# Last attention: the score products of a tile ahead of the value products of the tile before

## The chip, the cores and the metric

The kernel runs on one core of a Trainium2 chip. The metric is the device time of one execution in microseconds (us). Before the change the median of three runs was 1890.3 us (1888.55 to 1895.66).

## What is computed

Four layers, each an attention block and a feed-forward block behind gates, run over 1024 tokens (16 sequences of 64, 256 features) and a context of the same size. The change lies in the attention of the last layer, in which queries of every tile go through layer norms, through attention over the tile's own tokens and through attention over the context. Cut to its core:

```python
ln_out = _ln(hidden_states, ln_w, ln_b)
q = _ln(_fp8_linear(ln_out, wq, ...).reshape(b, s, g, hpg, d), qln_w, qln_b)
k = _ln(_fp8_linear(ln_out, wk, ...).reshape(b, s, g, d), kln_w, kln_b)
v = _fp8_linear(ln_out, wv, ...).reshape(b, s, g, d)
core = _gqa(q, k, v)              # softmax(q k^T * scale) v
...
qx = _ln(_fp8_linear(ln_out, wqx, ...), qxln_w, qxln_b)
kx, vx = split(cond @ w_kv_x.T);  kx = _ln(kx, kxln_w, kxln_b)
xout = _gqa(qx, kx, vx)
cat = concatenate([core, xout])
return _div_clamp_fp8(cat, proj_smooth) @ wproj.T * (proj_in_scale * proj_w_scale)
```

## The kernel before

Each layer is a stage, and each stage is written out by hand for five engines: PE (TensorE), ACT (ScalarE), DVE (VectorE), POOL (GpSimd) and SP (the queue that issues the loads). Engines work in order, and semaphores tie them together. The stage of the last attention is `attn3`. Its work is cut into 4 units of 8 tiles, 32 tiles in all. A tile is 128 tokens (two sequences) and one unit is 8 of the 16 heads of either the context attention ("crossed", the first and the third unit) or the self attention (the second and the fourth).

A software pipeline runs over the turns `i` of a loop on every engine. In one turn PE does, in this order: four projections of tile i (`project`: two for queries, keys, values; L1809 in a crossed unit and L1814), the output product of tile i-4 (`output`, L1865), the first transpose of tile i-1 (`turn`, the keys, L1823), the transposes of the probabilities of tile i-2 (`turn_probs`, L1841), two more transposes of tile i-1 (the queries), the values of tile i-2 (`values`: probabilities times v, L1852) and the scores of tile i-1 (`scores`: queries times keys, L1832).

These are the waits that matter around the change:

- `scores(n)` waits until ACT has stored all three transposes of its tile (`stored`, 3n+3; `store`, L1906) and until the DVE has read the scores before (`exp_go`).
- `values(n)` waits until ACT has stored the transposed probabilities (`pt_stored`; `store_probs`, L1916), until v is evacuated, and until ACT has read the result before (`y_ready`).
- `project` has two PSUM banks that it shares with `output` (`free_ring`): each use waits until the use two places before it has been evacuated by ACT (`evacuated`; `evacuate`, L1897), or added by the DVE for an output.
- The last transpose of a tile waits until the first one, the keys, is stored by ACT.

ACT's turn is: the first evacuation of tile i, the exp of tile i-2 (`exps`, L1911, which waits for `less_max` of the DVE, L2066 and L2067), the other three evacuations, in some turns the preparation of weights and of inputs (`high_part`, L1944 and L1948; `scale_x`, L1954), the store of the keys, `store_probs`, two stores of queries, and `scale_out` of tile i-2 (L1924, eight instructions), which waits for the values (`o_ready`). The DVE's turn is `less_max`, the statistics of the evacuated tile (L2046), `normalise_probs` (L2073 to L2075), `spread`, `add_out` (L2089) and `quantise` (L2083 and L2019 to L2022), which waits for `scale_out` of an earlier turn; in seven turns the DVE also makes quantised inputs (`take`). POOL's turn is `normalise` (L1997 and L2001) and the lower part of a weight (L1992).

Of the kernel before, what the change touches and what calls it, by code (L numbers as in the profile page):

```python
# [1190 lines left out]
def wait(eng, sem, value):  # L1191

    if not isinstance(value, int) or value > 0:
        eng.wait_ge(sem, value)
# [482 lines left out]
def attn3(c, before):  # L1677
# [3 lines left out]
    with ExitStack() as st:  # L1681
# [57 lines left out]
        def live(n):  # L1739
            return 0 <= n < NS  # L1740
# [10 lines left out]
        def slot(n, j):  # L1751

            return 3 * (n % 2) + j
# [13 lines left out]
        with nc.Block() as block:  # L1767
# [10 lines left out]
            def _(pe):  # L1778
# [10 lines left out]
                def project(n, j):  # L1789
                    x, t, cross = n // 8, n % 8, crossed(n)  # L1790
                    bank = free_ring(("P", n, j))
                    tile = slice(t * P, t * P + P)
                    if j < 2:
                        if t == 0:
                            pe.wait_ge(lo_done, number[x, f"q{j}"] + 1)
                        if j == 0 and n in (0, 4, 8, 12):
                            pe.wait_ge(x_ready, {0: 1, 4: 2, 8: 5, 12: 8}[n])
                        s, w_ = (3 if cross else 0), weights.wq[:, x % 2, :, :, 512 * j:512 * j + 512]
                    else:
                        w_ = weights.wk if j == 2 else weights.wv  # L1800
                        s = j - 1
                        if t == 0:
                            if cross:
                                pe.wait_ge(weights.kv_in, 32 * (x // 2 + 1))
                            else:
                                pe.wait_ge(lo_done, number[x, "kv"[j - 2]] + 1)
                    if j >= 2 and cross:
                        for k in range(KC):
                            last = nc.tensor.matmul(ps[:, bank, :], c.ctxT[:, k, tile], weights.kv[:, j - 2, k, :],  # L1809
                                                    start=k == 0, stop=k == KC - 1)  # L1810
                    else:
                        for k in range(KC):
                            for low in range(2):
                                last = nc.tensor.matmul(ps[:, bank, :], xq[:, XQ[s], k, tile], w_[:, low, k, :],  # L1814
                                                        start=k == 0 and low == 0, stop=k == KC - 1 and low == 1)
                    last.then_inc(proj_ready, 1)

                def turn(n, j):
                    m = 3 * n + j
                    pe.wait_ge(norm_ready, m + 1)  # L1820
                    wait(pe, stored, m - 1)
                    for h in range(4):
                        last = nc.tensor.transpose(ps[:, 2 + m % 2, h * P:(h + 1) * P],  # L1823
                                                   qs[:, slot(n, j), h * HD:(h + 1) * HD], c.ident[:])
                    last.then_inc(turned, 1)

                def scores(n):
                    pe.wait_ge(stored, 3 * n + 3)
                    wait(pe, exp_go, n)
                    for pair in range(4):  # L1830
                        for r in range(2):
                            last = nc.tensor.matmul(ps[:, 4, (pair * 2 + r) * 64:(pair * 2 + r + 1) * 64],  # L1832
                                                    qT[:, r, 2 * pair:2 * pair + 2, :], kT[:, pair, r * 64:(r + 1) * 64],
                                                    start=True, stop=True)
                    last.then_inc(s_ready, 1)

                def turn_probs(n):
                    pe.wait_ge(probs_ready, n + 1)
                    wait(pe, pt_stored, n)
                    for pair in range(4):  # L1840
                        last = nc.tensor.transpose(ps[:, 5, pair * P:(pair + 1) * P], probs[:, pair * P:(pair + 1) * P],  # L1841
                                                   c.ident[:])
                    last.then_inc(pt_turned, 1)

                def values(n):
                    pe.wait_ge(pt_stored, n + 1)
                    pe.wait_ge(evacuated, 4 * n + 4)
                    wait(pe, y_ready, 2 * n)
                    for pair in range(4):
                        for r in range(2):  # L1850
                            rows = slice(64 * r, 64 * r + 64)
                            last = nc.tensor.matmul(ps[:, 6 + r, pair * P:(pair + 1) * P],  # L1852
                                                    v[rows, n % 3, pair * HD:(pair + 1) * HD], probsT[rows, pair, :],
                                                    start=True, stop=True)
                    last.then_inc(o_ready, 1)

                def output(n):
                    x = n // 8
                    bank = free_ring(("F", n, 0))
                    pe.wait_ge(a_ready, n + 1)  # L1860
                    if n % 8 == 0:
                        pe.wait_ge(lo_done, number[x, "p1"] + 1)
                    for h in range(8):
                        for low in range(2):
                            last = nc.tensor.matmul(ps[:, bank, 0:HID], attnT[:, h, :], weights.wp[:, x % 2, low, h, :],  # L1865
                                                    start=h == 0 and low == 0, stop=h == 7 and low == 1)
                    last.then_inc(f_ready, 1)

                for i in range(NS + 4):
                    if live(i):  # L1870
                        for j in range(4):
                            project(i, j)
                    if live(i - 4):
                        output(i - 4)
                    if live(i - 1):
                        turn(i - 1, 0)
                    if live(i - 2):
                        turn_probs(i - 2)
                    if live(i - 1):
                        turn(i - 1, 1)  # L1880
                        turn(i - 1, 2)
                    if live(i - 2):
                        values(i - 2)
                    if live(i - 1):
                        scores(i - 1)

            @block.scalar
            def _(act):
# [850 lines left out]
```

## Time and profile before

| | before |
|---|---|
| median of three runs | 1890.3 us |
| the profiled execution | 1894.22 us |
| its span, first to last instruction | 1892.5 us |
| PE busy in the span | 1439.3 us (76%) |
| DVE, ACT, POOL busy | 1048.9, 717.4, 559.7 us |
| the last attention stage, first projection to last output product | 1250.6 to 1680 us |
| mean granted TensorE clock | 0.843 |

Busy time is the time in which an engine works on an instruction. A granted clock of 1.00 is TensorE's upper level, 2.4 GHz, and 0.50 its lower level, 1.2 GHz. In a timeline a line holds one instruction or several of a kind in a row; the bracket at its end tells how long the engine had been idle and which engine, tile and line released it.

### The profile page before, as it was taken

Reading aid. Unit: us, or ns where it says so; the run is one execution under the profiler, and the core shown is the slowest. Engines: PE = TensorE matmul, PEld = TensorE weight load, DVE = VectorE, ACT = ScalarE, POOL = GpSimd, SP = SyncE. Lnnn points to the kernel's source line nnn. Section 1 sums busy time; section 2 is a strip of 40 time slices with the busy share of each in tenths; the row PEclk is TensorE's granted clock in tenths of the full one; section 3 lists DMA queues with packets and bytes.
Section 4 is the critical chain, followed back from the end, with each engine's and each line's share of the span. In section 5 each row is a group of like instructions: output and inputs, shape, how many; then the busy total and the mean of one; then the engine's idle time right before and its main releaser. Section 6 shows DMA issues by size and latency. Waiting matters only on the chain. (4 is left out here: it accounts for less than half of the span.)

```text
span 1892.5 us, 24449 instructions
## 1 busy us (share of the span) xinstructions
PE 1439.3 (76%) x7950; PEld 990.6 (52%) x7950; DVE 1048.9 (55%) x2542; ACT 717.4 (38%) x1387; POOL 559.7 (30%) x786
## 2 busy tenths in 40 slices
PE   4899983799997668557773767058899999958874
PEld 2666652455554544433331446036678778844773
DVE  3677646222223334778883422476999888844212
ACT  2454431111112211298883111046676767621100
POOL 1121110000000000111111433557889888812011
PEclk9899985899998789765555789567999999968997
DMA  4000000332330010089997236211110000014373
GB/s 190 1 0 0 0 0 22 100 96 79 97 83 15 1 59 25 0 148 186 180 179 167 68 138 205 79 34 34 56 34 24 23 24 2 1 59 180 116 251 118
DMA packets 184376, 145.48 MB, mean 77 GB/s; under 512 B 143356, under 2 KB 162652, under 8 KB 181980
## 3 DMA queue, kind: packets, MB, share of 16 engines
q1 hardware_dynamic: 172156, 92.16, 20.8%
q0 software_dynamic: 9328, 48.11, 7.3%
q10 hardware_dynamic: 2800, 4.06, 0.6%
q8 instruction: 48, 0.79, 0.2%
q14 instruction: 44, 0.36, 0.1%
HBM read 94.09 MB, written 14.55 MB: 57 GB/s over the span
## 5 line engine op out<-in xcount | busy, mean ns | idle before, releaser
L2001 POOL TENSOR_SCALAR qs<-qs,neg_mean,rstdh 128x128 f32<-128x128 f32 x384 | 218.2, 582 | 3.4
L237 POOL TENSOR_TENSOR rstd<-ve,mhalf 128x4 f32<-128x4 f32 x20 | 20.5, 1027 | 538.0 <-DVE ve L225 538.0
L824 PE MATMUL psum<-xT,wgu 128*128 128x512 f32 x384 | 175.0, 599 | 4.9 <-DMA wd<-in_L_dn 4.9
L2582 DVE TENSOR_REDUCE m<-psum 128x1 f32<-128x1024 f32 x128 | 151.7, 1221 | 30.7 <-PE psum L2506 28.8
L2552 ACT ACTIVATE pi<-psum,nb,sq 128x1024 uint16<-128x1024 f32 x128 | 153.2, 1201 | 23.4 <-POOL nb L2570 22.2
L177 PE MATMUL psum<-ident,norm 128*128 128x128 f32 x144 | 34.6, 427 | 159.4 <-ACT norm L252 139.3
L857 DVE TENSOR_TENSOR hT<-psum,silu 128x512 f32<-128x512 f32 x48 | 33.2, 692 | 186.6 <-ACT silu L847 186.6
L326 PE MATMUL psum<-xT,wgu 128*128 128x512 f32 (+1 forms) x224 | 104.3, 620 | 14.2 <-DVEq L358 14.2
L824 PEld LDWEIGHTS psum<-xT,wgu 128*128 128x128 f32 x384 | 73.8, 193 | 78.7 <-issue 70.9
L177 PEld LDWEIGHTS psum<-ident,norm 128*128 128x128 f32 x144 | 25.4, 214 | 169.0 <-ACT norm L252 147.6
L847 ACT ACTIVATE silu<-psum 128x512 f32<-128x512 f32 x48 | 28.7, 597 | 220.7 <-PE psum L824 220.7
L989 PE MATMUL psum<-xgT,w 128*128 (+3 forms) x736 | 89.6, 280 | 21.4 <-DMA w<-in_L_w,widx 17.8
L989 PEld LDWEIGHTS psum<-xgT,w 128*128 128x128 f32 (+1 forms) x736 | 85.0, 183 | 29.8 <-issue 29.3
L2506 PE MATMUL psum<-kT,qT 64*128 64x512 bf16 x256 | 76.4, 595 | 28.0 <-ACT pi L2552 25.0
L1997 POOL TENSOR_TENSOR rstdh<-veh,mhalf 128x12 f32<-128x12 f32 x32 | 73.6, 2300 | 72.1 <-DVE veh L2060 72.1
L1516 POOL TENSOR_TENSOR rstdh<-veh,mhalf 128x4 f32<-128x4 f32 x40 | 40.3, 1008 | 183.7 <-DVE veh L1425 183.7
L2570 POOL TENSOR_SCALAR nb<-m,less 128x1 f32<-128x1 f32 x128 | 34.2, 267 | 201.3 <-DVE m L2582 201.3
L835 PE MATMUL psum<-wd,hT 128*128 128x256 f32 x384 | 90.8, 379 | 0.4 <-DVE hT L862 0.4
L835 PEld LDWEIGHTS psum<-wd,hT 128*128 128x128 f32 x384 | 72.9, 190 | 30.7 <-issue 22.5
L2046 DVE BATCH_NORM_STATS2 st<-qs 128x6 f32<-128x128 f32 x384 | 80.2, 277 | 12.8 <-ACT qs L1897 12.8
L2516 PEld LDWEIGHTS psum<-v,pT 128*128 128x128 bf16 x1024 | 37.2, 105 | 88.7 <-DMA pT<-pi 71.6
L1814 PE MATMUL psum<-wq,xq 128*128 128x512 f32 x256 | 73.4, 432 | 11.7 <-DVE xq L2022 11.7
(341 smaller groups left out, 3178.5 us busy)
## 6 DMA issues: line engine op xcount, KB each, us to landing
wgu<-in_L_gu SPq DMA_DIRECT2D x30, 256.0 KB, 2.7
by_row<-L_comb SPq DMA_DIRECT2D x16, 384.0 KB, 4.4
by_row<-L_comb SPq DMA_DIRECT2D x16, 256.0 KB, 4.5
raw<-in_L_wproj SPq DMA_DIRECT2D x8, 512.0 KB, 3.7
L_outs<-xg SPq DMA_DIRECT2D x31, 128.0 KB, 1.7
wd<-in_L_dn SPq DMA_DIRECT2D x24, 128.0 KB, 2.5
L_wq<-in_L_wq SPq DMA_DIRECT2D x1, 2048.0 KB
L_wo<-in_L_wo ACTq DMA_DIRECT2D x1, 2048.0 KB
```

The source lines that it names most:

```text
L177: last = c.nc.tensor.transpose(c.psum[:, t // 2, k * 256 + t % 2 * P:k * 256 + t % 2 * P + P], src[:, t, k * P:(k + 1) * P], c.ident[:])
L326: last = nc.tensor.matmul(c.psum[0:f, 2 * half + u, :], wgu[:, b, k, u * f:(u + 1) * f], xT[:, k, half * HALF:(half + 1) * HALF], start=k ...
L824: last = nc.tensor.matmul(c.psum[:, 2 * half + side, :], wgu[:, u, k, side * P:(side + 1) * P], c.xT[:, k, half * HALF:(half + 1) * HALF], ...
L835: last = nc.tensor.matmul(c.psum[:, 4 + 2 * half + q // 2, q % 2 * HID:(q % 2 + 1) * HID], hT[:, half, q * P:(q + 1) * P], wd[:, u, :], st ...
L989: last = nc.tensor.matmul((ups if side else gates)(u)[:, n * P:(n + 1) * P], w[:, u, at:at + f], xgT[:, k, bass.ds(m * P, P)], start=k == ...
L1814: last = nc.tensor.matmul(ps[:, bank, :], xq[:, XQ[s], k, tile], w_[:, low, k, :], start=k == 0 and low == 0, stop=k == KC - 1 and low == 1)
L1997: chain.after(g.tensor_tensor(rstd[:, n % 2, :], ve[:, n % 2, :], mhalf[:], ALU.pow))
L2001: last = g.tensor_scalar(part, part, neg_mean[:, n % 2, col:col + 1], rstd[:, n % 2, col:col + 1], ALU.add, ALU.mult)
L2046: chain.add(g.bn_stats(st6[:, 4 * ((1, 2, 0)[j]) + h, :], qs[:, slot(n, (1, 2, 0)[j]), h * HD:(h + 1) * HD]))
L2506: last = nc.tensor.matmul(c.psum[:, 2 * ((i * H + h) % 3) + f, :], qT[rows, int(h % 2 != f), h // 2, i * P:(i + 1) * P], kT[rows, h, :], s ...
L2552: nc.scalar.activation(pi[:, h % RING2, :], c.psum[:, 2 * ((i * H + h) % 3):2 * ((i * H + h) % 3) + 2, :].rearrange("p b n -> p (b n)"), A ...
L2582: g.tensor_reduce(m[:, h:h + 1], c.psum[:, 2 * ((i * H + h) % 3):2 * ((i * H + h) % 3) + 2, :], XY, ALU.max).then_inc(max_ready, 1)
```

## The change

In each turn of PE's loop the scores of tile i-1 are issued in front of the values of tile i-2, where they were issued behind them. Nothing else differs: the functions, their waits and their data are the same, and so is the order on every other engine. There are 31 turns in which both steps are there.

```diff
@@ -1879,10 +1879,10 @@
                     if live(i - 1):
                         turn(i - 1, 1)
                         turn(i - 1, 2)
+                    if live(i - 1):
+                        scores(i - 1)
                     if live(i - 2):
                         values(i - 2)
-                    if live(i - 1):
-                        scores(i - 1)
```

## Rows read from the trace of the kernel before

**Rows 1.** Windows: stretch, length, busy us of PE, PEld, DVE, ACT, POOL, clock, DMA

```profile
1378.00:1460.00 82.00, 75.90 (x559) 64.20 (x557) 76.94 (x202) 60.14 (x129) 72.44 (x95) 1.00 0.07 21
...
1565.00:1650.00 85.00, 84.18 (x624) 71.87 (x625) 75.10 (x231) 58.68 (x131) 69.90 (x103) 1.00 0.01 1
...
1500.53:1513.40 12.87, 12.28 (x81) 9.33 (x81) 11.29 (x30) 9.76 (x20) 11.97 (x15) 1.00 0.12 41
```

**Rows 2.** Waits, 1250 to 1660: engine, line, releaser: total, times, longest

```profile
DVE mx L2066 <- PE psum L1832: 26.3, 23, 3.6
...
PE psum L1823 <- ACT kT L1906: 13.8, 11, 3.7
...
ACT probs L1911 <- DVE probs L2067: 11.1, 8, 3.7
...
PEld psum L1832 <- ACT qT L1906: 6.9, 29, 1.1
```

**Rows 3.** Timeline of PE, one tile of the last unit: start, length, instructions

```profile
1571.85 1.31 PE L1823 MATMUL psum<-ident,qs 128*128 128x128 f32 x8
1573.10 1.16 PE L1852 MATMUL psum<-probsT,v 64*128 64x128 f32 x16
1574.28 2.00 PE L1832 MATMUL psum<-kT,qT 128*128 128x64 f32 x16
1576.08 2.11 PE L1814 MATMUL psum<-wq,xq 128*128 128x512 f32 x8
1578.03 1.11 PE L1814 MATMUL psum<-wk,xq 128*128 128x512 f32 x4
...
1579.98 2.03 PE L1865 MATMUL psum<-wp,attnT 128*128 128x256 f32 x16
1581.86 0.60 PE L1823 MATMUL psum<-ident,qs 128*128 128x128 f32 x4
...
1585.15 2.00 PE L1832 MATMUL psum<-kT,qT 128*128 128x64 f32 x16
```

**Rows 4.** Timeline of ACT, the same tile, and the last tile's exp

```profile
1572.77 1.45 ACT L1906 ACTIVATE qT<-psum,L_norms 128x512 f32<-128x512 f32 x2
1574.31 2.18 ACT L1924 ACTIVATE norm<-psum,smooth_inv 128x128 bf16<-128x128 f32 x8
1577.30 0.60 ACT L1897 ACTIVATE qs<-psum 128x512 f32<-128x512 f32 x1 [0.81 <-PE psum L1814]
...
1578.31 0.59 ACT L1897 ACTIVATE qs<-psum 128x512 f32<-128x512 f32 x1
...
1582.49 0.78 ACT L1906 ACTIVATE kT<-psum,L_norms 128x512 f32<-128x512 f32 x1 [1.71 <-PE psum L1823]
...
1653.97 0.63 ACT L1911 ACTIVATE probs<-probs 128x512 f32<-128x512 f32 x1 [1.28 <-DVE probs L2067]
```

**Rows 5.** Timeline of PE, the tile whose exp waited longest for the DVE

```profile
1363.07 2.00 PE L1832 MATMUL psum<-kT,qT 128*128 128x64 f32 x16
...
1371.58 2.02 PE L1814 MATMUL psum<-wv,xq 128*128 128x512 f32 x4 [3.65 <-ACT qs L1897]
...
1379.34 0.88 PE L1832 MATMUL psum<-kT,qT 128*128 128x64 f32 x6
```

**Rows 6.** Timeline of PE, a long wait and a shorter one

```profile
1304.52 1.09 PE L1823 MATMUL psum<-ident,qs 128*128 128x128 f32 x4 [3.67 <-ACT kT L1906]
1305.53 2.08 PE L1852 MATMUL psum<-probsT,v 64*128 64x128 f32 x16
1307.54 3.67 PE L1832 MATMUL psum<-kT,qT 128*128 128x64 f32 x16
...
1390.20 0.63 PE L1823 MATMUL psum<-ident,qs 128*128 128x128 f32 x4 [1.80 <-ACT kT L1906]
```

**Rows 7.** Windows behind the long wait and around the shorter one, columns as above

```profile
1304.50:1314.00 9.50, 9.48 (x44) 8.33 (x45) 4.71 (x8) 4.91 (x13) 8.37 (x12) 0.52 0.00 0
...
1387.00:1400.00 13.00, 9.85 (x72) 8.10 (x71) 12.48 (x27) 9.84 (x22) 11.87 (x14) 1.00 0.00 0
```

## The prediction

> **What bounds the kernel now.** I read the windows first, to find which engine is full in the stage, then the waits, then one tile's instructions on PE and on ACT. In the second half of the stage PE is the bound: 84.2 us busy of 85, the DVE at 75.1 and ACT at 58.7; in the first half the DVE has 76.9 of 82 and PE 75.9, so there the two share it [rows 1]. The waits then tell what holds the scores, the step that is moved forward: their weight load waits for ACT's store of the queries (qT), 29 times, 6.9 us in all, and for nothing else [rows 2].
>
> One tile of the last unit shows why these waits are so short [rows 3, 4]. I write s for the start of a tile's scores. The last transpose of queries starts 0.56 before the values (1573.10 - 0.56 = 1572.54) and ends before 1573.16. ACT stores the two query halves from 1572.77 to 1574.22. The values run on PE from 1573.10 to 1574.26, in just that time, and the scores start at 1574.28. So the values fill a hole: had they not been there, PE would have waited for ACT until 1574.22 all the same. Their operands are ready early (the probabilities were stored right after the keys), those of the scores last.
>
> **What the change does, part by part.** No instruction is added or removed. In 31 turns of the loop the scores of tile i-1 stand in front of the values of tile i-2. The waits move with them: no DMA is issued by PE, and the queues of SP and POOL keep their order.
>
> (a) *The scores do not come earlier.* They wait for the third store, which ends 1574.22 whatever PE does. PE, which had 1.18 us of values there, waits 1.12.
>
> (b) *The values come later, and the next tile's projections with them.* Scores 0 to 1.80, values 1.80 to 2.98, projections from 2.98 where they started at 1.80 [rows 3]. Cost 1.18.
>
> (c) *ACT's queue.* ACT's next instructions are the eight that scale the values' result (L1924, 2.18 us, about 2.08 to the start of a successor); behind these stand the four evacuations and the exp. Before, they started 0.05 after the values' end, at 1574.31, and ACT then sat idle for 0.81 until the first projection was there [rows 4]. Now they start at s+3.02 and hold ACT until s+5.10. The first projection is ready 1.22 after the projections' start (1577.30 - 1576.08), at s+4.20, so its evacuation is 0.90 late. PE has two banks for the projections, so the third (wk) waits for that evacuation: s+5.10+0.60+0.05 = s+5.75. Without it, the third would start 1.95 after the first (1578.03 - 1576.08), at s+4.93. Cost 0.82. The fourth projection waits for the second evacuation, which stands behind the exp: s+5.10+1.01+0.60 = s+6.71, against s+5.75+0.95 = s+6.70 on PE; nothing more is lost there.
>
> (d) *The rest of the tile keeps its distances.* From wk's start to the output product 1.95, to the first transpose 3.83, from there to the store of the keys 0.63 and to the next scores 2.66 [rows 3, 4]: 5.75+3.83+0.63+2.66 = 12.87; with the fourth projection's few hundredths I take 12.95, against 10.87 before. So **+2.07 per tile** where PE was the bound.
>
> What stands behind the late steps has room. The result of the values is quantised on the DVE near the end of the next turn. The DVE's normalisation of the probabilities moves by 2.0, as does the transpose that waits for it. POOL has 9 us of work in a tile that now takes 13.
>
> Summed over the stage (31 turns and the end):
> - 10 self-attention tiles without any wait for the DVE: 10 x 2.07 = 20.7.
> - 7 cross-attention tiles of the third unit; one that prepares weights takes 12.87 us from scores to scores now, with PE at 12.28 of them [rows 1]. Their first two projections are the same, so the same 1.18 and 0.82 come in, and the later ones, the weight preparation on ACT and the key store all follow from these: 7 x 2.0 = 14.0.
> - 4 tiles of the first half in which ACT's preparation of weights, not the DVE, set the length; this work follows the third and fourth evacuation, which move too: 4 x 2.05 = 8.2.
> - 7 tiles in which the exp waits on ACT for the DVE. The eight such waits are 11.1 us, the longest 3.7, the one in the last tile 1.28 [rows 2, 4], so six short ones make 6.1. A late exp is what the new order makes anyway: it now comes at s+5.6, after the DVE in these six. They gain back the 6.1 and 0.1 of restart each, save 1.4 that the two cross-attention tiles among them hid before: 6 x 2.05 - 6.7 + 1.4 = 7.0. The seventh took 16.27; its fourth projection, behind the late exp and an evacuation, started at s+8.51 [rows 5]. The DVE works without a break into this tile and its lateness moves along with s, so I leave that projection at s+8.6, 1.85 behind the s+6.75 of (c): 12.95 + 1.85 = 14.8. That is -1.5, since PE's wait before it is split in two and the lower clock that followed it (e) should not come. Together 5.5.
> - The first two turns, at the lower clock, where the values take 2.08 [rows 6] and end after the queries' store. Here the scores do start earlier, by 0.8 and 1.0; the second pays 2.0 for its own values: 0.2 together.
> - The last turn and the end of the stage. ACT was idle for 1.28 before the exp [rows 4]; the scaling that comes 3.0 later leaves that exp 1.6 late, and this happens a second time in the end, where only the last tile is left: 3.2.
>
> That is 20.7+14.0+8.2+5.5+0.2+3.2 = 51.8.
>
> (e) *The clock.* In this stage PE fell to its lower level (1.2 of 2.4 GHz) after waits of 3.67 us (granted clock 0.52 in the 9.5 us behind it) and 3.65 us (four projection matmuls took 2.02 us behind it, 1.11 elsewhere), and kept 1.00 around one of 1.80 [rows 3, 5 to 7]. The new waits of 1.12 and 0.82 are shorter, and 5 us lie between them. But in two tiles of the first half a wait of 1.80 before the last transpose now has the 1.12 behind it, only 0.56 later: 2.9 together, nearer to the waits that cost the clock. A fall at that place takes 1.67 on the scores (3.67 against 2.00) and 0.92 on the values [rows 3, 6] and some of the projections, less what ACT's lateness hides: 3 us. The cost of both is between 0 and 6; I take 3.
>
> The sum is +55. The profiled execution took 1894.2 us, with a span of 1892.5; the runs' median is 1890.3. So 1949 against the profiled execution, and **1945 against the median**, which I give.
>
> By the Trainium skill, "TensorE: Matmul & The Clock Gate", section "A second HAM failure mode: psum-queue depth-cycling", a PE that often idles for a moment between groups of matmuls swings between its clock levels. By that rule the loss would not be confined to two tiles, and the time would be the third rival's. Here the trace speaks against it so far, by the 1.80 us that left the clock at 1.00 [rows 6, 7].
>
> **The rivals.**
> - *Only (b) is paid, (c) is hidden* (chance 0.12). If ACT gets through the scaling faster, or the evacuation is not what the third projection waits for, a tile costs 1.18 in place of 2.07. The 0.81 of idle time before the first evacuation [rows 4] speaks for some cover, but the scaling now starts when the projections do, and its 0.05 + 2.08 pass the 1.22 by 0.91. 29 times about 0.9 less: 55 - 3 - 26 = +26, so 1916.
> - *Faster* (0.02). The scores start 1.18 earlier since the values no longer stand in front, and DVE, which waits 26.3 us for scores in the stage [rows 2], gets them at once: 1890 - 26 = 1864. It decides at whether the queries' store ends before the values would. This holds in the first two turns only; in the others the weight load waits for qT.
> - *The clock swings in all tiles that have a wait before the last transpose* (0.09). There are 11 such waits, 13.8 us together [rows 2]; at 3 us each 33 in place of 3: 52+33 = +85, so 1975. If every tile fell, 30 x 3 = 90 would make it +142, 2032.
> - *No change within what can be told* (0.03): the DVE is the bound throughout, and PE's waits are its own slack. For it speaks 76.9 of 82; against it 75.1 of 85 [rows 1], so it could hold for the first half alone, which is worth 8.2+5.5 of the sum: +41.
>
> **How the numbers follow.** Forecast 0.74, around 1945, from 1931 (the first half absorbed) to 1958 (both clock falls and less gained back from the DVE). The range reaches to the first and the third rival: 1914 to 1975. A measurement of this kernel tells about 0.5%, 9.5 us, from no change. Faster 0.02, same 0.03, slower 0.95.
>
> **What would show it.** In the changed kernel's trace, PE's wait before the scores should be about 1.1 us in each tile, released by ACT's qT; ACT should have no idle time between the scaling and the first evacuation (0.81 now); the third projection should wait some 0.8 us for an evacuation; and the tiles of the last unit should stand 12.9 us apart. The prediction is wrong if the scores start before 1.67 us after the last transpose's start, if the third projection does not wait, or if the granted clock falls in the last unit.

## The result, and the profile after

The changed kernel takes 1976.2 us (median of four runs, 1967.2 to 1980.7) against 1889.4 us of the kernel before beside it: ratio 1.0448, 95% interval 1.0401 to 1.0494. That is 87 us slower where 55 were forecast. The sign and the steps (a) to (d) hold; step (e), the clock, does not. The profiled execution took 1980.65 us, with a span of 1978.9.

The loss lies in the stage. From the start of the first projection to that of the last output product it took 425.8 us before (1250.60 to 1676.42) and takes 509.8 now (1249.64 to 1759.40): 83.9 more. I use this stretch to compare kernels below, since what lies outside of it differs between profiled executions by up to 10 us (1459.4 to 1469.1 us), whatever is changed in the stage.

The page of the profile after, its part 5, and then the waits of the stage (1250 to 1750), in the same columns as [rows 2]:

```profile
L1832 PE MATMUL psum<-kT,qT 128*128 128x64 f32 x512 | 78.8, 318 | 34.6 <-ACT qT L1906 34.6
...
L1924 ACT ACTIVATE norm<-psum,smooth_inv 128x128 bf16<-128x128 f32 x256 | 69.7, 384 | 129.9 <-PE psum L1852 129.9
```

```profile
DVE st L2046 <- ACT qs L1897: 88.2, 35, 3.3
PEld psum L1832 <- ACT qT L1906: 42.8, 32, 1.4
DVE mx L2066 <- PE psum L1832: 42.5, 30, 3.6
PE psum L1832 <- ACT qT L1906: 34.6, 32, 1.1
...
PE psum L1823 <- ACT kT L1906: 14.8, 11, 3.7
...
PE psum L1814 <- ACT qs L1897: 7.6, 13, 0.7
```

The weight load of the scores waited 6.9 us for the stored queries before and waits 42.8 us now, in all 32 tiles. ACT waits 129.9 us for the values before it scales them (7.1 before). The DVE, for whom the scores were moved forward, waits longer for them than before (42.5 us against 26.3).

One tile of the last unit on PE, and its part on ACT, which answer to [rows 3, 4]:

```profile
1629.50 1.32 PE L1823 MATMUL psum<-ident,qs 128*128 128x128 f32 x8
1631.93 2.00 PE L1832 MATMUL psum<-kT,qT 128*128 128x64 f32 x16 [1.11 <-ACT qT L1906]
1633.86 1.16 PE L1852 MATMUL psum<-probsT,v 64*128 64x128 f32 x16
1634.95 2.13 PE L1814 MATMUL psum<-wq,xq 128*128 128x512 f32 x8
1637.78 1.18 PE L1814 MATMUL psum<-wk,xq 128*128 128x512 f32 x4 [0.70 <-ACT qs L1897]
...
1644.98 2.00 PE L1832 MATMUL psum<-kT,qT 128*128 128x64 f32 x16 [1.11 <-ACT qT L1906]
```

```profile
1635.06 2.18 ACT L1924 ACTIVATE norm<-psum,smooth_inv 128x128 bf16<-128x128 f32 x8 [3.19 <-PE psum L1852]
1637.08 0.65 ACT L1897 ACTIVATE qs<-psum 128x512 f32<-128x512 f32 x1
```

The scores wait 1.11 us behind the last transpose. The projections start 3.02 us after the scores, where it was 1.80. ACT starts the scaling 3.13 after the scores' start and goes from it straight to the first evacuation, without the 0.81 us of idle time of [rows 4]. The third projection waits 0.70. The tile takes 13.05 us, against 10.87.

A tile of the third unit, and then the windows of most of the third and of the last unit, in the columns of [rows 1]:

```profile
1533.76 0.63 PE L1823 MATMUL psum<-ident,qs 128*128 128x128 f32 x4 [0.57 <-ACT kT L1906]
1535.49 2.55 PE L1832 MATMUL psum<-kT,qT 128*128 128x64 f32 x16 [1.11 <-ACT qT L1906]
1537.98 2.08 PE L1852 MATMUL psum<-probsT,v 64*128 64x128 f32 x16
...
1539.99 3.76 PE L1814 MATMUL psum<-wq,xq 128*128 128x512 f32 x8
...
1552.67 2.66 PE L1832 MATMUL psum<-kT,qT 128*128 128x64 f32 x16 [1.11 <-ACT qT L1906]
```

```profile
1488.00:1603.00 115.00, 102.83 (x560) 79.05 (x560) 70.86 (x206) 63.85 (x134) 77.88 (x99) 0.85 0.06 19
1619.00:1736.00 117.00, 100.91 (x700) 84.83 (x701) 81.75 (x242) 63.77 (x147) 73.37 (x115) 0.95 0.00 1
```

Here the values take 2.08 us and the two projections 3.76, the times of the lower clock (1.16 and 2.1 at the upper). The granted clock is 0.85 and 0.95 where it was 1.00 [rows 1]. I call such a stretch at the lower clock a fall. This tile takes 17.18 us. Beyond the two tiles that ran at the lower clock before as well, 16 tiles have values of 2.08 us.

### The profile page after: what moved, and what is told of

Read it like the earlier page. It is cut to its first block and busy times, and to the rows that moved or that the text cites. A ratio compares the mean times of both kernels' runs of the same rounds, so it can differ in the third digit from the quotient of the medians.

```text
span 1978.9 us, 24449 instructions
## 1 busy us (share of the span) xinstructions
PE 1488.1 (75%) x7950; PEld 1030.4 (52%) x7950; DVE 1026.5 (52%) x2542; ACT 714.8 (36%) x1387; POOL 555.8 (28%) x786
## 5 line engine op out<-in xcount | busy, mean ns | idle before, releaser
L2001 POOL TENSOR_SCALAR qs<-qs,neg_mean,rstdh 128x128 f32<-128x128 f32 x384 | 212.3, 571 | 3.4
L1924 ACT ACTIVATE norm<-psum,smooth_inv 128x128 bf16<-128x128 f32 x256 | 69.7, 384 | 129.9 <-PE psum L1852 129.9
L847 ACT ACTIVATE silu<-psum 128x512 f32<-128x512 f32 x48 | 28.7, 597 | 220.8 <-PE psum L824 220.8
L1832 PE MATMUL psum<-kT,qT 128*128 128x64 f32 x512 | 78.8, 318 | 34.6 <-ACT qT L1906 34.6
L1814 PE MATMUL psum<-wq,xq 128*128 128x512 f32 x256 | 90.3, 508 | 11.7 <-DVE xq L2022 11.7
L1832 PEld LDWEIGHTS psum<-kT,qT 128*128 128x128 f32 x512 | 73.5, 228 | 42.8 <-ACT qT L1906 42.8
```

Of the source, the lines that this page charges most:

```text
L2001: last = g.tensor_scalar(part, part, neg_mean[:, n % 2, col:col + 1], rstd[:, n % 2, col:col + 1], ALU.add, ALU.mult)
```

## The experiments

Theory A: the change costs some 55 us by the two waits that it makes on PE, and the rest by falls of the clock, which come from the wait ahead of the scores. Rival B: the falls come from the other wait, the third projection's, or from PE having less to do in all. Rival C: the wait ahead of the scores is itself all the cost. The first four runs below stood beside 13 runs of the kernel before with a median of 1890.3 us, the last three beside 17 runs with 1890.9 us.

**The wait ahead of the scores is filled (e1_fill).** `values` has a parameter that leaves its signal out.

```diff
+                    if live(i - 1) and live(i - 2):
+                        values(i - 2, signal=False)
                     if live(i - 1):
                         scores(i - 1)
                     if live(i - 2):
                         values(i - 2)
```

> The changed kernel, with the values of tile i-2 computed once more in PE's wait ahead of the scores of tile i-1 (the first computation signals nobody and is overwritten). PE then works where it waited 1.11 us, while the order scores, values, projections and ACT's late scaling stay. Theory A (some 27 us of the 87 are falls of the clock, and they come from the wait ahead of the scores): no falls in the third and the last unit, values at 1.16 us in every tile, tiles of the last unit 13.1 us apart without the 14.24 ones, time about 1945. Rival B (the falls come from the third projection's wait of 0.70 us, or from PE having less to do in all): falls stay where they are, time 1965 to 1980. Rival C (the wait ahead of the scores is itself all the cost): 1900 or less.

Measured: 1948.4 us, ratio 1.0296 (1.0259 to 1.0333). PE in two tiles of the last unit, and the windows of the third and last unit:

```profile
1636.73 1.16 PE L1852 MATMUL psum<-probsT,v 64*128 64x128 f32 x16
1637.91 2.00 PE L1832 MATMUL psum<-kT,qT 128*128 128x64 f32 x16
...
1640.93 2.13 PE L1814 MATMUL psum<-wq,xq 128*128 128x512 f32 x8
1643.77 1.19 PE L1814 MATMUL psum<-wk,xq 128*128 128x512 f32 x4 [0.70 <-ACT qs L1900]
...
1650.98 2.00 PE L1832 MATMUL psum<-kT,qT 128*128 128x64 f32 x16
```

```profile
1480.00:1600.00 120.00, 111.56 (x785) 84.37 (x782) 81.83 (x238) 70.58 (x151) 91.03 (x114) 1.00 0.06 20
1600.00:1700.00 100.00, 93.62 (x728) 78.21 (x728) 72.36 (x220) 57.20 (x132) 63.65 (x101) 1.00 0.01 1
```

A second computation of the same values fits into the wait and costs no time. The tile keeps its 13.07 us and its 0.70 of waiting, but the clock stays at 1.00 and 28 us are gone. Rival C does not hold, since what remains, 58 us, is not the wait ahead of the scores, which is filled. Nor does the first half of rival B: in these units the wait of the third projection alone brings no fall (one is left in the first half of the stage). The filling also gives PE 1.16 us more work in each tile, so it does not by itself exclude that the falls come from PE having less to do in all; e2_split bears on that.

The fall that is left in the first half, on PE:

```profile
1396.10 0.63 PE L1823 MATMUL psum<-ident,qs 128*128 128x128 f32 x4 [1.79 <-ACT kT L1909]
...
1398.56 3.67 PE L1832 MATMUL psum<-kT,qT 128*128 128x64 f32 x16
```

It comes right behind the wait of 1.8 us ahead of the last transpose of a tile, the one that left the clock at 1.00 in the kernel before [rows 6, 7].

**ACT's scaling in two pieces (e2_split).** Four scalings stay where they were, four go behind the fourth evacuation, in the 14 turns in which ACT prepares nothing.

```diff
                         evacuate(i, 3)
+                    if live(i - 3) and split(i):
+                        scale_out(i - 3, range(4, 8))
...
                     if live(i - 2):
-                        scale_out(i - 2)
+                        scale_out(i - 2, range(4 if split(i + 1) else 8))
```

> The changed kernel, with ACT's eight scalings of a tile cut in two in the 14 turns without preparation of weights or inputs: four stay ahead of the first evacuation, four go behind the fourth. Theory A (0.7 to 0.9 us per tile are lost because the first evacuation stands behind the scaling): in these turns the third projection waits no more, tiles of the last unit 12.2 us apart in place of 13.07, time lower by 14 x 0.85 = 12, so 1964 if the falls of the clock stay. Rival (the third projection waits for something else, or the four later scalings delay the store of the keys): tiles stay at 13.0, time 1970 to 1980. If the falls come from the wait of 0.70 us, those of the last unit go as well: 1960.

Measured: 1967.4 us, ratio 1.0409 (1.0370 to 1.0448); the stage is 501.0 us in place of 509.8. PE in two tiles of the last unit:

```profile
1620.74 2.66 PE L1832 MATMUL psum<-kT,qT 128*128 128x64 f32 x16 [1.11 <-ACT qT L1906]
1623.32 2.08 PE L1852 MATMUL psum<-probsT,v 64*128 64x128 f32 x16
...
1635.87 2.00 PE L1832 MATMUL psum<-kT,qT 128*128 128x64 f32 x16 [1.11 <-ACT qT L1906]
...
1640.86 1.11 PE L1814 MATMUL psum<-wk,xq 128*128 128x512 f32 x4
...
1647.99 2.62 PE L1832 MATMUL psum<-kT,qT 128*128 128x64 f32 x16 [1.11 <-ACT qT L1906]
```

The third projection no longer waits, and a tile at the upper clock takes 12.12 us (1635.87 to 1647.99), 0.93 less. So the 0.70 of waiting is ACT's scaling. But the tile with the fall takes 15.13 (1620.74 to 1635.87), where it was 14.24 in the changed kernel (1658.03 to 1672.27). The windows of the two, the changed kernel's first, and the third projection of that one:

```profile
1658.03:1672.27 14.24, 12.72 (x80) 10.62 (x80) 9.60 (x30) 7.47 (x17) 8.52 (x14) 0.88 0.00 1
...
1620.74:1635.87 15.13, 13.94 (x80) 11.89 (x81) 10.10 (x31) 7.70 (x17) 8.97 (x14) 0.77 0.00 0
```

```profile
1665.05 1.20 PE L1814 MATMUL psum<-wk,xq 128*128 128x512 f32 x4 [0.33 <-ACT qs L1897]
```

A fall costs 3.0 us here in place of 1.2, mostly because the clock is down for more of the tile (0.77 against 0.88). ACT's lateness had hidden a smaller part: the third projection waits 0.33 there in place of 0.70, so 0.37 of the slow products cost nothing. The gain in the stage, 8.8 us, stays under 12 for these reasons. Falls come in every other tile though the 0.70 is gone, which is the second thing that speaks against rival B. Nor do they follow PE's idle time in all: in the last unit PE waits 1.11 us in a tile in place of 1.81, and in these two profiled executions the granted clock is lower with less waiting (0.87 from 1608.61 to 1717.74, against 0.95 in the changed kernel).

**Both edits (e3_fill_split).** The changes of e1_fill on PE and of e2_split on ACT together, in their main lines:

```diff
+                        values(i - 2, signal=False)
...
+                        scale_out(i - 3, range(4, 8))
```

> Both edits together: the wait ahead of the scores filled, ACT's scaling cut in two in 14 turns. Theory A: the gains add, 1976 - 31 - 12 = 1933, and what is left in a tile of the last unit is the 1.2 us of the values' place alone: 12.1 us. If the two edits act on the same loss (the falls), the gain is that of the larger one alone: 1945.

Measured: 1940.9 us, ratio 1.0264 (1.0228 to 1.0301). Scores of three tiles of the last unit on PE:

```profile
1617.75 2.00 PE L1832 MATMUL psum<-kT,qT 128*128 128x64 f32 x16
1629.86 2.00 PE L1832 MATMUL psum<-kT,qT 128*128 128x64 f32 x16
1641.99 2.00 PE L1832 MATMUL psum<-kT,qT 128*128 128x64 f32 x16
```

Tiles are 12.12 us apart: 10.87 and the 1.22 of the values' new place. The stage is 473.3 us, 13.7 less than with the filling alone (487.0), so there the split's gain adds to the filling's, and in full, since no fall takes part of it (8.8 alone). The median fell by 7.5 only; in the profiled executions the other 6.6 us went outside of the stage, which no edit touches.

**The old order with a quarter of the values (e4_hole).**

```diff
                 def values(n):
...
-                    for pair in range(4):
+                    for pair in range(1):
```

> The kernel before, with values of one head pair in place of four (part of the computation is left out): values end 0.9 us earlier, in front of the scores in the old order. Theory A (the values only fill PE's wait for the queries' store): the scores start where they did, no tile gets shorter while the clock is full, and the wait of about 0.9 us brings falls of the clock by itself: 1890 to 1915. Rival (the values are work that the scores wait for): tiles of the last unit fall from 10.88 to 10.0, time 1865. Rival B (the falls need the third projection's wait): 1885 to 1892, with no more falls than before.

Measured: 1896.1 us, ratio 1.0022 (0.9993 to 1.0051). PE in one tile of the last unit:

```profile
1574.81 0.49 PE L1852 MATMUL psum<-probsT,v 64*128 64x128 f32 x4
1575.99 2.00 PE L1832 MATMUL psum<-kT,qT 128*128 128x64 f32 x16 [0.68 <-ACT qT L1906]
...
1586.87 2.00 PE L1832 MATMUL psum<-kT,qT 128*128 128x64 f32 x16 [0.68 <-ACT qT L1906]
```

The tile stays at 10.88 us; with three quarters of the value products gone, PE waits 0.68 instead, and this tile gets no faster. That the values stood in a hole is shown. In the second half one tile falls to the lower clock (14.43 us in place of 12.87), in the first half a few do (granted clock 0.94 from 1320 to 1480, 0.99 before). The wait here is 0.68, not the 0.9 that I expected.

**The wait filled with transposes (e5_turns).**

```diff
+                    if live(i - 1) and live(i - 2):
+                        wait(pe, y_ready, 2 * (i - 2))
+                        for q in range(10):
+                            nc.tensor.transpose(ps[:, 6, q % 4 * P:(q % 4 + 1) * P], c.ident[:], c.ident[:])
                     if live(i - 1):
                         scores(i - 1)
```

> The changed kernel with PE's wait ahead of the scores filled by ten transposes of the identity matrix (1.1 us by the 0.109 us at which transposes follow each other in the trace) in place of value products. Theory A1 (the clock needs PE occupied, whatever it does): no falls in the third and last unit, as with the value products, time 1943 to 1951. Rival A2 (transposes do not count for the clock as products do): the falls stay, values at 2.08 us in the third unit, time 1965 to 1980.

Measured: 1949.2 us, ratio 1.0313 (1.0273 to 1.0353). PE around one wait, and the windows as above:

```profile
1631.99 1.25 PE L1885 MATMUL psum<-ident 128*128 128x128 f32 x10
1633.27 2.00 PE L1832 MATMUL psum<-kT,qT 128*128 128x64 f32 x16
```

```profile
1480.00:1600.00 120.00, 110.86 (x725) 84.36 (x723) 78.80 (x234) 71.89 (x156) 90.63 (x120) 1.00 0.06 19
1600.00:1700.00 100.00, 94.23 (x693) 80.14 (x693) 75.20 (x230) 57.06 (x127) 63.07 (x93) 1.00 0.01 1
```

The clock stays at 1.00 and the time is that of e1_fill. The stage takes 481.1 us: this is the changed order with no fall between its first three tiles and the end of the stage, 55.2 above the kernel before, and the falls of the changed kernel are the other 28.7.

**ACT's stores in an order that fits (e6_stores).**

```diff
-                    if live(i - 2):
-                        store_probs(i - 2)
                     if live(i - 1):
                         store(i - 1, 1)
                         store(i - 1, 2)
+                    if live(i - 2):
+                        store_probs(i - 2)
```

> The changed kernel with ACT's order changed to match: the two stores of queries stand ahead of the store of the transposed probabilities. Theory A (the scores wait for the last store of queries alone): the scores start some 0.3 us earlier, PE's wait ahead of them falls from 1.11 to about 0.8, a tile of the last unit from 13.07 to 12.8; without change in the falls 1976 - 30 x 0.3 = 1967, with the falls gone, as where the wait was 0.68, 1940. Rival (the scores wait for something behind the stores): 13.07 and 1976.

Measured: 1955.3 us, ratio 1.0330 (1.0280 to 1.0380). Scores of two tiles of the last unit on PE:

```profile
1643.89 2.00 PE L1832 MATMUL psum<-kT,qT 128*128 128x64 f32 x16 [0.87 <-ACT qT L1906]
1656.71 2.00 PE L1832 MATMUL psum<-kT,qT 128*128 128x64 f32 x16 [0.87 <-ACT qT L1906]
```

PE's wait goes from 1.11 to 0.87 and the tile from 13.05 to 12.82: the scores follow the store. The time is between the two expected ones, and the falls are not gone. The windows of the third and of the last unit:

```profile
1483.07:1604.25 121.18, 108.47 (x641) 81.97 (x641) 80.54 (x237) 71.51 (x151) 88.46 (x113) 0.93 0.06 18
1604.25:1711.31 107.06, 96.97 (x640) 80.87 (x640) 76.16 (x232) 61.00 (x137) 67.12 (x103) 0.92 0.00 1
```

In the third unit the granted clock is higher than in the changed kernel (0.93 against 0.85), in the last unit lower (0.92 against 0.95), and without those that were slow before as well, 14 tiles have slow values in place of 16. So the length of the wait alone does not tell how often the clock falls; what picks the tiles stays open. It need not be the same in each execution either: the four runs lie between 1944.1 and 1964.1 us. With this order too the scores forward are slower than the old order.

**The old order with PE kept busy (e7_busy).** `keep_busy` multiplies the identity with the context and writes to the values' bank, which the next values overwrite.

```diff
+                def keep_busy(i, times):
+                    wait(pe, y_ready, 2 * (i - 2))
+                    for _ in range(times):
+                        nc.tensor.matmul(ps[:, 6, :], c.ident[:], c.ctxT[:, 0, 0:HALF], start=True, stop=True)
+
+                keep_busy(0, 8)
...
+                            if i == 8 and j == 3:
+                                keep_busy(i, 4)
                             project(i, j)
...
+                        if i == 1:
+                            keep_busy(i, 1)
                         turn(i - 1, 1)
+                        keep_busy(i, {1: 1, 2: 3, 3: 4, 5: 2, 9: 2}.get(i, 0))
                         turn(i - 1, 2)
+                        if i == 1:
+                            keep_busy(i, 1)
```

> The kernel before, in the old order, with products that nobody reads put on PE where it waits longest in this stage: 8 ahead of the first projection, 1 each ahead of the second and third transposes and the scores of tile 0, 3, 4, 2 and 2 ahead of the last transpose in turns 2, 3, 5 and 9, and 4 ahead of the fourth projection of turn 8. If the clock is what these waits cost beyond their own length, the first tiles run at the upper clock: scores to scores 18.1, 19.2 and 15.7 us fall to about 17, 14.5 and 13, the tile of 16.27 to 14.7, together 10 to 15 us: 1876 to 1881. Rival (the first tiles are bound by ACT and POOL at either clock, or the fill delays the transposes): 1885 to 1895.

Measured: 1880.2 us, ratio 0.9945 (0.9926 to 0.9964): 0.55% less than the kernel before, a small gain, but the interval stays under 1. PE in an early tile, and the window of the stage's first part:

```profile
1281.35 1.16 PE L1852 MATMUL psum<-probsT,v 64*128 64x128 f32 x16
1282.52 2.00 PE L1832 MATMUL psum<-kT,qT 128*128 128x64 f32 x16
...
1291.05 3.60 PE L1872 MATMUL psum<-ctxT,ident 128*128 128x512 f32 x8
...
1296.61 2.00 PE L1832 MATMUL psum<-kT,qT 128*128 128x64 f32 x16
```

```profile
1250.00:1320.00 70.00, 65.96 (x334) 42.47 (x334) 62.03 (x163) 48.14 (x89) 57.17 (x71) 1.00 0.11 37
```

The early tiles run at the upper clock (1.00 in this window, 0.76 before): scores to scores 14.78, 14.09 and 12.87 us where they were 18.13, 19.24 and 15.69, and the late tile 14.56 for 16.27. The stage takes 411.7 us in place of 425.8. Products that nobody reads pay here, since the waits that they fill cost more by the clock behind them.

## Why the prediction was right or wrong

- *What bounds* and (a): right. The scores wait for the store of the queries in all 32 tiles, 1.11 us in most (the shortest 0.87) where 1.12 was forecast, and the old order's values filled that hole (e4_hole).
- (b): right. The projections start 3.02 after the scores, 1.22 later; forecast 1.18.
- (c): right. ACT goes from the scaling to the evacuation without a break, and wk starts 5.85 after the scores, where s+5.75 was forecast; e2_split takes the wait away by splitting the scaling alone.
- (d): right within a tenth. 13.05 against 12.95; in the third unit 14.57 and 15.05 in the tiles without a fall (1488.69 to 1518.31, and e1_fill throughout); most tiles of that unit cost 2.2 in e1_fill where 2.0 was forecast.
- The seven tiles with a late DVE: 4.7 us in e5_turns against 5.5. The seventh changed by -3.1 there, not by -1.5: in the changed kernel the DVE's maximum began 4.4 us after the scores (DVE at 1379.04, PE's scores at 1374.66), soon enough for an exp that is late by ACT anyway, so the 1.85 that I added did not come.
- The sum without the clock, 51.8, is 55.2 in e5_turns, of which some 2 come from the filling itself in the third turn, at the lower clock (20.95 us for that tile, 18.86 in the changed kernel). The end of the stage, from the scores of tile 30 on, cost 3.0 in e5_turns where 3.2 was forecast, but 6.6 in the changed kernel: there the scores of the last tile (3.68 us, 2.00 before) and the values behind them (2.08, 1.16 before) ran at the lower clock.
- (e): wrong, and this is the step that failed. "The new waits of 1.12 and 0.82 are shorter, and 5 us lie between them" took each wait by itself and held it against the longest waits of the trace; so only two tiles were to fall, for 3 us. In place of that 16 tiles ran their values at the lower clock, and that is most of the 28.7 us between the changed kernel's stage and that of e5_turns. The row that I leaned on, one wait of 1.80 around which the clock kept 1.00, was a single event: behind the same wait in the same tile the clock fell in e1_fill, and kept 1.00 in e5_turns. It said nothing of a wait of 1.1 that comes in every tile. And two tiles at 3 us was mis-sized both ways: a fall cost 2.1 in a tile of the third unit (17.18 against 15.05), 1.2 in the last unit, and 3.0 in e2_split, where the clock stayed down longer. By the prediction's own sign, a granted clock that falls in the last unit (0.95), it was wrong here.
- The third rival named 1975, with a chance of 0.09, and came close by luck. It counted 11 falls at 3 us, 33 in all; there were 16, at less than 2 us each on average, 28.7 with the end of the stage, on top of a sum that was 3.4 too low. Its place was wrong as well: the falls were not bound to the tiles with a wait ahead of the last transpose, since the last unit has none and fell in every other tile of its second half (14.24 against 13.07). The time ended 1.2 us above the upper end of the range, which was that rival's.
- The Trainium skill, "TensorE: Matmul & The Clock Gate", section "A second HAM failure mode: psum-queue depth-cycling", tells of a kernel in which PE idled for a moment between groups of matmuls often enough that its clock swung between the two levels. The trace agrees: granted clock 0.85 with a wait of 1.11 us in each tile, 1.00 with that wait filled. I had set it aside for one row.

## What to carry to other kernels

An operation that stands ahead of another in a queue may cost nothing because it fills a wait; before moving it away, see when the operand of the one behind it is ready, and what the queue will do until then. A short wait on TensorE that returns in every tile is to be priced with the clock behind it, both levels taken from rows, and no single longer wait that went well is evidence against it. Where such a wait can't be removed, products that nobody reads can be cheaper than idling (e1_fill, e7_busy).

## What the runs showed of the hardware

- A wait of 1.11 us in each tile brought the granted clock of the third unit from 1.00 to 0.85; with that wait filled it was 1.00, though the wait of 0.70 stayed (e1_fill). At 0.87 it was 0.93 in the third unit, but 0.92 in the last, where a wait of 1.11 left 0.95 (e6_stores); at 0.68, in the old order, one tile fell in the second half of the stage and a few in the first (e4_hole).
- Transposes kept the clock up in such a wait as well as products did: 1.00 in both (e5_turns, e1_fill).
- One wait of 1.8 us ahead of a tile's last transpose is no rule either way: the clock kept 1.00 behind it in the kernel before and in e5_turns, and fell in e1_fill.
- The price of a fall goes first by how long it lasts: 1.2 us in a tile with a granted clock of 0.88, 3.0 in one with 0.77 (e2_split). ACT's lateness hid 0.37 of the slow products in the first.
